# Routing stage: slot columns compared four at a time on VectorE, token numbers multiplied in by ScalarE

**Profile.** One profiled execution on the slowest core, in us unless ns is written; L12 is line 12 of the kernel. 1 busy time (PEld: TensorE's weight loads), 2 busy tenths in 40 slices (PEclk: granted clock), 3 DMA queues, 4 the chain that ended last, 5 costly groups with the idle time before them and its releaser, 6 DMA issues. The chain is left out here.

```text
span 1928.2 us, 27948 instructions
## 1 busy us (share of the span) xinstructions
PE 1857.3 (96%) x9512; PEld 1383.2 (72%) x9513; DVE 976.2 (51%) x1667; ACT 735.4 (38%) x1433; POOL 658.8 (34%) x535
## 2 busy tenths in 40 slices
PE   5999999999999789999999999899999999999999
PEld 3445555555554367899999999787888888888887
DVE  4777777777778369333333332355433333333333
ACT  2667777777776532344434443321001010101000
POOL 2677777777775601322222222201110101010100
PEclk9999999999999979999999999999999999999999
DMA  8777768776773443433233342252512121111111
GB/s 148 111 116 124 111 121 123 121 107 123 121 106 61 164 125 102 150 126 104 95 123 123 122 125 83 84 178 91 167 33 77 39 71 44 65 44 65 44 44 44
DMA packets 117637, 193.90 MB, mean 101 GB/s; under 512 B 11856, under 2 KB 43600, under 8 KB 117552
## 3 DMA queue, kind: packets, MB, share of 16 engines
q1 hardware_dynamic: 106912, 157.93, 36.6%
q0 software_dynamic: 10640, 34.87, 6.3%
HBM read 99.40 MB, written 42.21 MB: 73 GB/s over the span
## 5 line engine op out<-in xcount | busy, mean ns | idle before, releaser
L432 DVE TENSOR_REDUCE maxcol<-ps_m 128x1 f32<-128x512 f32 x512 | 329.8, 685 | 151.3 <-PE ps_m L596 148.7
L360 ACT ACTIVATE e<-ps_e 128x512 f32<-128x512 f32 x512 | 288.7, 599 | 163.8 <-PE ps_e L591 161.5
L1487 ACT ACTIVATE s_silu<-s_ps_g 128x512 f32<-128x512 f32 x77 | 46.0, 598 | 555.5 <-PE s_ps_g L1610 555.5
L1455 POOL DMA_INDIRECT s_chosen<-routed,s_slot_now x64 | 63.8, 997 | 561.6 <-DVE s_total L1541 550.9
L1566 DVE TENSOR_TENSOR s_h_f<-s_silu,s_ps_u 128x512 f32<-128x512 f32 x77 | 52.9, 688 | 391.6 <-PE s_ps_u L1610 366.5
L137 POOL TENSOR_TENSOR e<-e 128x2048 f32<-128x2048 f32 x64 | 224.5, 3508 | 65.9 <-ACT e L360 65.9
L591 PE MATMUL ps_e<-qside,kside 98*128 98x512 f32 x512 | 222.7, 439 | 6.4 <-DMA qside<-maxrow 4.3
L596 PE MATMUL ps_m<-kside,qside 97*128 97x512 f32 x512 | 212.2, 419 | 11.4 <-DMA qside<-qm_lo 8.8
L591 PEld LDWEIGHTS ps_e<-qside,kside 98*128 98x128 f32 x512 | 96.6, 190 | 121.2 <-ACT e L360 81.1
L1117 DVE TENSOR_TENSOR e_h_lo<-e_ps_h,e_h_hi 128x256 fp32r<-128x256 f32 (+1 forms) x136 | 41.9, 350 | 224.5 <-ACT e_h_hi L913 224.5
L1622 PE MATMUL s_ps_y<-s_d_hi,s_h_hi 128*128 128x512 f32 x352 | 137.7, 391 | 0.9 <-DVE s_total L1552 0.5
(11 more groups left out here) (244 smaller groups left out, 3931.7 us busy)
## 6 DMA issues: line engine op xcount, KB each, us to landing
routed<-keep_y SPq DMA_DIRECT2D x68, 256.0 KB, 2.0
kside<-q_hi SPq DMA_DIRECT2D x64, 256.0 KB
qside<-qm_hi SPq DMA_DIRECT2D x64, 256.0 KB
keep_rows<-in_x SPq DMA_DIRECT2D x16, 512.0 KB, 3.9
kside<-q_lo SPq DMA_DIRECT2D x32, 256.0 KB
qside<-qm_lo SPq DMA_DIRECT2D x32, 256.0 KB
attn<-xo SPq DMA_DIRECT2D x32, 256.0 KB, 2.6
keep_rows<-attn SPq DMA_DIRECT2D x8, 1024.0 KB, 5.7
```

The source lines that it names most:

```text
L360: act.activation(e[kb][:, g, :], ps_e[g % 2][:, :], ACT.Exp, scale=SCALE).then_inc(e_done, 1)
L432: dve.reduce_max(maxcol[par][:, g * KB + kb:g * KB + kb + 1], ps_m[g % 2][:, :], AX.X).then_inc(max_done, 1)
L1455: pool.indirect_dma_start(out=chosen[k][s % 2][:], out_offset=None, in_=routed, in_offset=bass.IndirectOffsetOnAxis(ap=slot_now[:, k, s:s ...
L1487: act.activation(silu[:], ps_g[:], ACT.Silu).then_inc(silu_done, 1)
```

**Old kernel.**

- median of three runs: 1930.73 us (1927.83 to 1930.81)
- profiled execution: its time, its span: 1929.96 us, 1928.2 us
- PE busy: 1857.3 us, 96%
- PEld busy: 1383.2 us, 72%
- DVE busy: 976.2 us, 51%
- ACT busy: 735.4 us, 38%
- POOL busy: 658.8 us, 34%
- 728 to 761 us, four stretches (33.00 us): PE / DVE / ACT busy: 32.10 / 32.16 / 10.52 us, granted clock 1.00

**Reference program.**

```python
def ffn(x, ...):
    probs = softmax(x @ gate_w.T)
    top_w, top_i = top_k(probs, 2); top_w = top_w / top_w.sum(-1)
    combine = (top_w[..., None] * one_hot(top_i, 8)).sum(-2)
    h = silu(x @ w_gate[e]) * (x @ w_up[e])          # for each expert e, width 352
    moe_out = sum_e combine[..., e] * (h @ w_down[e])
    sh = silu(x @ sw_gate) * (x @ sw_up)             # width 1408
    return moe_out + (sh @ sw_down) * sigmoid(x @ shared_gate_w)
out = x + ffn(attention(x, mask, Wq, Wo), ...)
```

**Modification.** One VectorE instruction now compares the iota of columns with the slot columns of four pairs and writes `one_at` (128x4x82, fp32). ScalarE then copies each of its four columns with the token number as the scale, into `token_at` (fp32r), one instruction a column, and raises the semaphore that the matmul waits for. ScalarE does the rounds of a chunk's first half ahead of its SiLU, and those of the second half behind the SiLU and the high part of chunk `t + 2`; the split of the first expert's weights (`split(0, 0)`) still stands at the end of chunk 8.

```diff
--- before.py
+++ after.py
@@ -673,6 +673,7 @@
     HOT = 4
     is_row = [sb(f"is_row{n}", [P, RO, P], f32r) for n in range(HOT)]
     token_at = [sb(f"token_at{n}", [P, RO, NCOL], f32r) for n in range(HOT)]
+    one_at = [sb(f"one_at{n}", [P, RO, NCOL], f32) for n in range(HOT)]
     ps_r = bank("ps_r", [P, 2, NBLK, NE])
     ps_id = ps_r[:].rearrange("p a b e -> p (a b e)")[:, 0:NCOL]
     full_t = [bank(f"ps_t{n}", [P, GT]) for n in range(2)]
@@ -694,7 +695,7 @@
 
     chain, shifted, expd, both, ranked, copied, bounds_done = (sem(n) for n in (
         "chain", "shifted", "expd", "both", "ranked", "copied", "bounds_done"))
-    row_hot, token_hot, id_mm, ids_done = (sem(n) for n in ("row_hot", "token_hot", "id_mm", "ids_done"))
+    row_hot, one_hot, token_hot, id_mm, ids_done = (sem(n) for n in ("row_hot", "one_hot", "token_hot", "id_mm", "ids_done"))
     base, consts, raw_in = sem("base"), sem("consts"), sem("raw_in")
     hi_done, lo_done = sem("hi_done"), sem("lo_done")
     now_done, first_in, rows_in, rows_done = sem("now_done"), sem("first_in"), sem("rows_in"), sem("rows_done")
@@ -878,6 +879,14 @@
                 act.wait_ge(a_u_mm, t - 1)
             act.activation(a_hi[t % 2], a_raw[t % 2][:], ACT.Copy).then_inc(a_whi, 1)
 
+        def number_tokens(m, n):
+
+            act.wait_ge(one_hot, m + 1)
+            for c in range(RO):
+                at = slice(RO * m + c, RO * m + c + 1)
+                act.activation(token_at[n][:, c, :], one_at[n][:, c, :], ACT.Copy,
+                               scale=token[:].rearrange("p k b -> p (k b)")[:, at]).then_inc(token_hot, 1)
+
         up_high(0)
         act.wait_ge(shifted, 1)
         act.activation(big["expd"][:], big["shifted"][:], ACT.Exp).then_inc(expd, 1)
@@ -887,13 +896,18 @@
             act.wait_ge(a_t_mm, m + 1)
             act.activation(a_x_hi[:, m, :], a_ps_t[m % 2], ACT.Copy).then_inc(a_xhi, 1)
         up_high(1)
+        act.wait_ge(consts, ALL_CONSTS)
         for t in range(SI):
+            for m in rounds_after(t, 0):
+                number_tokens(m, m % HOT)
             act.wait_ge(a_g_mm, t + 1)
             if t >= 2:
                 act.wait_ge(a_h_done, t - 1)
             act.activation(a_silu[t % 2][:], a_ps_g[t % 2], ACT.Silu).then_inc(a_silu_done, 1)
             if t + 2 < SI:
                 up_high(t + 2)
+            for m in rounds_after(t, 1):
+                number_tokens(m, m % HOT)
             if t == SI - 3:
                 split(0, 0)
 
@@ -1086,10 +1100,8 @@
 
                 dve.wait_ge(id_mm, RO * (m - HOT + 1))
             of = slice(RO * m, RO * (m + 1))
-            col, is_token = slot_col[:].rearrange("p k b -> p (k b)"), token[:].rearrange("p k b -> p (k b)")
-            for c in range(RO):
-                at = slice(RO * m + c, RO * m + c + 1)
-                dve.tensor_scalar(token_at[n][:, c, :], iota_c[:], col[:, at], is_token[:, at], ALU.is_equal, ALU.mult).then_inc(token_hot, 1)
+            dve.tensor_tensor(one_at[n][:], same(iota_c[:], NCOL), each(slot_col[:].rearrange("p k b -> p (k b)")[:, of], NCOL),
+                              ALU.is_equal).then_inc(one_hot, 1)
             dve.tensor_tensor(is_row[n][:], same(iota_r[:], P), each(slot_row[:].rearrange("p k b -> p (k b)")[:, of], P),
                               ALU.is_equal).then_inc(row_hot, 1)
 
```

**After the run.** New time over old: 1.009, so slower.

The changed kernel took 1948.0 us (median of six runs, 1945.54 to 1955.9), the kernel before 1930.35 us (six runs): a ratio of 1.009, 95% interval 1.0073 to 1.0107, so 17.6 us slower. The forecast was 1936.8 us.

What follows compares the result with a forecast made beforehand. TensorE, busy with its own work between 728 and 761 us, was taken as the bound, the gather following directly. Terms 5.1 + 1.6 - 0.9 = 5.8 us, passed on whole, plus a little for the clock, gave 1936.8 us, range 1931.5 to 1942.

Steps and rivals of the forecast that it cites:

- VectorE's relief is worth 0.9 us and no more: Shared projection, 728 to 761 us: one 128x328 compare a round ends TensorE's 0.9 us of waits for row indicators, nothing more.
- The id matmuls of chunks 6, 7 and 8 wait behind the high part: After the up matmuls of chunks 6 to 8: 2.75 us instead of 1.0, plus 1.7 us each.
- The split of the expert's weights adds 1.6 us in chunk 9: ScalarE, ahead of chunk 9's numbering: 5.5 us against 4.0 of TensorE's own work, plus 1.6 us.
- In one stretch the granted clock was 0.91, so a little is added: 770 to 790 us, TensorE idle 3.3 us: granted clock 0.91, not 1.00, so a little is added to the sum.
- The way to the other side: First gather and the waits behind it absorb the shift, only 0.9 us is gained: 1929.8 us; faster had chance 0.04.

**Why the prediction was wrong.**

Direction and place were right, the size was not: 6.1 us more were forecast (1936.8 against 1930.7), 17.6 measured, outside the range of 1931.5 to 1942.

**The main cause.** In ScalarE's order of work the copies that multiply in the token numbers for the second half of a chunk stood behind its high part of the weights for chunk `t + 2`. That part cannot start before this chunk's up matmuls end, while TensorE wanted those copies at just that moment, for the id matmuls that place the token numbers. TensorE waited 2.3 us in each of chunks 6 to 8 and then ran the following matmuls at half clock, twelve of them in 5.1 to 5.3 us instead of 2.9. With only the place of the copies in ScalarE's order changed, the loss fell from 17.6 to about 3 us (ratio 1.0016); with the split of the expert's weights also moved behind the last copies it was gone (1929.57 against 1929.71 us, ratio 0.9998, 0.9985 to 1.001). The amount of work on ScalarE was the same in all three.

**VectorE's relief is worth 0.9 us and no more.** Right within what can be told. VectorE's compares halved, 0.50 us for four columns instead of 1.02, and once ScalarE's order was mended the stage, from the first id matmul to the cast of the ids, took 27.1 us against 28.3 before, 1.2 us less, and the measured time did not move by more than its interval of about 2 us either way. TensorE filled this stage before the change and fills it then.

**The id matmuls of chunks 6, 7 and 8 wait behind the high part.** The mechanism was right, the term too small. The forecast was 2.75 us from the end of a chunk's up matmuls to the end of its eight id matmuls, 1.75 more than before. The trace has 4.3 us (738.62 to 742.95), of which 2.31 us are the wait, and in chunks 7 and 8 there is another wait of 0.40 inside the id matmuls. One part of what is missing is the length of a copy. It had been put at 0.13 to 0.15 us of step, from copies without a scale operand; the 64 copies take 348 ns and step by 0.26 us, so a round is 1.03 us, not 0.6. The other part is the clock, of which more below: four id matmuls took 0.61 us at 754.24 and 1.04 us at 755.25. That the scale operand makes the copy dearer was not measured alone. Plain copies took 0.46 us for 328 columns and 1.06 us for 1024, so on a straight line 82 columns would be an estimated 0.25 us, 0.1 less than with the scale. The Trainium skill, "ScalarE: Activation LUTs", section "What ACT_TABLE_LOAD costs", gives 186 ns + 0.833 ns an element with immediate operands, about 93 ns more for each pointer operand, and an overlap of about 93 ns back to back. By that an 82-column copy with a pointer scale is an estimated 347 ns, and the trace agrees with 348 ns. With one plain copy of 328 columns a round (0.46 us) and no multiplication by the token numbers TensorE still waited 1.66 us, and the kernel was still 9.7 us slower than before: shorter copies save, the order decides.

**The split of the expert's weights adds 1.6 us in chunk 9.** Missed as a term of this kernel. (By its own numbers, 5.5 against 4.0, the term was 1.5.) In the changed kernel TensorE did not wait there, because the halved clock brought it so late that the numbers were ready (copies done at 774.5 us, id matmuls at 774.73). With the split alone moved the waits summed to the same 7.9 us, and the stage took 45.0 us against 45.1. The term came to light when the earlier delays were taken away: 1.55 us with the waits filled by spare matmuls, 3.0 us with the copies moved ahead. Two terms in one chain were added as though each stood alone; one had hidden the other.

**In one stretch the granted clock was 0.91, so a little is added.** This is the step that failed. The sum without it was 1930.7 + 5.8 = 1936.5 us, so 0.3 us was added for a clock that cost at least 7 us. The waits for the operands of the id matmuls themselves grew from 0.9 to 7.9 us, 7.0 more, near the 5.8 of the forecast's sum. The stage grew by 16.7, and most of the other 9.7 is the half clock: behind each of the three waits the twelve following matmuls took 5.1 to 5.3 us instead of 2.9, 7 us in all, and the id matmuls around them ran slower too. Filling the waits with ten matmuls whose result nobody reads held the clock at 1.00 and brought the kernel from 17.6 down to 9.7 us above before, though TensorE had more work. The trace of the kernel before had shown the price for a single wait (timeline and stretch):

```profile
778.84 0.65 PE L1204 MATMUL e_ps_t<-keep_ident,e_rows 128*128 128x128 f32 x4 [2.29 <-POOL e_rows L849]
...
780.49 0.49 PE L1213 MATMUL e_ps_u<-e_hi_u,e_x_lo 128*128 128x352 f32 x1
780.78 0.49 PE L1213 MATMUL e_ps_u<-e_hi_u,e_x_hi 128*128 128x352 f32 x1
```

```profile
780.00:784.00 4.00, 4.00 (x16) 3.72 (x15) 1.17 (x3) 1.65 (x4) 1.51 (x2) 0.61 0.21 66
```

After 2.29 us of waiting a 352-column matmul steps by 0.29 us (780.49 to 780.78), where it steps by 0.16 in the same kernel at full clock (771.23 to 771.39). Four microseconds at 0.61 are an estimated 1.6 us of lost work behind one wait, 4.7 us behind three. The waits that were forecast, near that length, should have been priced with this behind them. The mean of 0.91 over 20 us blurred it.

**The way to the other side, that the first gather and the waits behind it absorb the shift.** They did not. The cast of the ids came 18.7 us later in the profiled run (779.66 against 760.92), 2.0 of them from a later start of the stage, and the first transposes of gathered rows came 18.9 us later (785.50 against 766.65). From the cast to the end of the span it was 1168.5 us against 1167.3, so nothing was won back.

**What stays open.** Counted from start to start, the 16.7 us are 7.4 more in the gaps behind the up matmuls of chunks 6 to 8, 7.0 more in the twelve matmuls behind each of them, and 2.3 more in the id matmuls and the cast. (A gap is a little longer than the wait shown, since the ends of matmuls are modelled: 738.62 to 741.09 is 2.47, shown as 2.31.) How much of the last 2.3 is the clock and how much the pace of the copies was not separated. Nor is it settled which short wait brings the half clock.

**What to carry to other kernels.**

When work moves to an engine with slack, write down what stands ahead of it in that engine's order and what that waits for; slack in the busy share says nothing if the queue's head waits for the very consumer of the new work. On TensorE, price a new wait twice: its own length, and the matmuls behind it at the half clock, from a place of the same trace where a wait of that length stands; the second price is a chance and not a certainty, as waits of 1.2 to 2.2 us at times left the clock alone. Price a small ScalarE instruction from one with the same kind of operands, not only the same size.

**What the runs showed of the hardware.**

- Short waits of TensorE brought the granted clock to half: 2.31 us did so three times of three in the changed kernel (4 us stretches down to 0.51, 0.50 and 0.55), and three of three again with the weight split alone moved; 1.66 us did so twice of three with one plain copy a round, and in the kernel before with only a wait added 1.54 us did and 1.21 us once of two. A wait of 1.55 us in the kernel with the filled waits did not (1.00 from 728 to 780 us), nor did one of 2.19 us, at 775.14, in the kernel with the copies and the split both moved (1.00 from 772 to 804 us), where 2.29 us in the same place of the kernel before was followed by 0.61. The length of the wait alone does not tell. The Trainium skill, "TensorE: Matmul & The Clock Gate", section "What's actually happening", has two states, 1.2 and 2.4 GHz, chosen by how busy the engine has been recently. The stretches at 0.50 with the step of a 512-column matmul at 0.43 us, and those at 1.00 with 0.23, agree with that.
- The half clock stayed on well into full work: in the changed kernel from the id matmuls at 741.09 us to about 748 us, though TensorE was busy nearly all that time. Each wait of 2.3 us there cost about as much again in the twelve matmuls behind it (5.1 us against 2.9).
- Sixteen ScalarE copies of 128x82 with the scale from memory took 4.15 us, four plain ones of 128x328, with the same number of elements, 1.56 us.
